# Graph attention layer: the order of VectorE and ScalarE in the first score steps, and the gates of the row gathers

## The edit

In steps 0 to 3 VectorE takes the source statistics of group s+2 ahead of the low part of side 1 of group s+1, and the first statistics of group 2 move into the step before. ScalarE normalises side 1 of group s+1 in one piece, behind the key copies and the high part of side 0, instead of in two halves between the key copies. From group 4 on, GpSimd starts the four destination gathers of a group behind the first half of K, not behind V of the same step; and the four source gathers behind the second transposes of the group three before (they end in that same step), not behind the first half of K in the step after. The constant `AHEAD` was 24, which is `EG - 1`, so what reads it is the same for the later steps.

```diff
-    FIRST, SETTLED, AHEAD = -2, 4, 24
+    FIRST, SETTLED = -2, 4
@@ gpsimd
                     elif g > XG and n == 0:
-                        pool.wait_ge(v_done, KD * (g - XG - 1) + KD)
+                        pool.wait_ge(k_done, 2 * (g - XG - 1) + 1)
                     elif XG < g < EG - 1 and n == GT:
-                        pool.wait_ge(k_done, 2 * (g - XG) + 1)
+                        pool.wait_ge(t_done[1], g + 1 - XG)
@@ vector
                     inverse_root(1)
+                    statistics(2, (0,))
                 elif s < SETTLED:
                     products(s)
                     low_part(s + 1, 0)
                     head_sums(s)
-                    if s == 0:
-                        statistics(2, (0,))
+                    statistics(s + 2, (1,))
                     low_part(s + 1, 1)
-                    statistics(s + 2, (1,))
                     inverse_root(s + 2)
                     statistics(s + 3, (0,))
-                elif s < AHEAD:
+                elif s < EG - 1:
...
-                elif s == EG - 1:
+                else:
@@ scalar
-                if SETTLED <= s < AHEAD:
+                if s >= SETTLED:
                     normalise(s + 1, 1, (0, 1, 2, 3))
                     root(s + 2)
-                elif 0 <= s < SETTLED:
-                    normalise(s + 1, 1, (0, 1))
                 key_copy(s, 0)
-                if -1 <= s < SETTLED:
+                if s == -1:
                     normalise(s + 1, 1, (2, 3))
                 key_copy(s, 1)
                 high_part(s + 1, 0)
-                if SETTLED <= s < AHEAD:
+                if 0 <= s < SETTLED:
+                    normalise(s + 1, 1, (0, 1, 2, 3))
+                if s >= SETTLED:
                     normalise(s + 2, 0, (0, 1, 2, 3))
```

## The computation

```python
h = relu(layernorm(x))                               # x: 50000 x 256
Q, K, V = h @ Wq, h @ Wk, h @ Wv                     # 8 heads of 32
scores = einsum('ehd,ehd->eh', Q[dst], K[src]) * SCALE    # 12500 edges
w = softmax of the scores over the edges of one dst
out = zeros.at[dst].add(V[src] * w)
out = layernorm(h + out @ Wo + bo)
out = layernorm(out + gelu(out @ w1 + b1) @ w2 + b2)
return x + out
```

## Where the time went without the edit

| | before |
|---|---|
| measured, median of 3 (lowest to highest) | 1663.91 us (1663.07 to 1664.6) |
| profiled execution, its own time | 1663.69 us |
| span of its trace | 1661.9 us |
| TensorE (PE) busy | 1598.9 us, 96% |
| VectorE (DVE) busy | 1511.2 us, 91% |
| ScalarE (ACT) busy | 1314.5 us, 79% |
| GpSimd (POOL) busy | 1270.7 us, 76% |

### Profiler output for the unedited kernel

How to read it: one execution, slowest core, us unless ns; L and a number is a source line. 1 busy time by engine, 2 the same in 40 slices (tenths; PEclk the granted TensorE clock), 3 DMA queues, 4 the chain that set the end, 5 groups by cost and what they waited for, 6 DMA issues and landing times.

```text
span 1661.9 us, 31044 instructions
## 1 busy us (share of the span) xinstructions
PE 1598.9 (96%) x10349; PEld 1438.5 (87%) x10349; DVE 1511.2 (91%) x4615; ACT 1314.5 (79%) x2419; POOL 1270.7 (76%) x1281
## 2 busy tenths in 40 slices
PE   5889999999989999999999999999999999999997
PEld 5778888866779999999999999999999999999997
DVE  5688889789469999999999999999999999999996
ACT  3677777545568888888888888888888888888884
POOL 7666764277678888888888888888888888888883
PEclk9999999999999999999999999999999999999999
DMA  5989695264367777777777777777777777777751
GB/s 177 346 302 358 231 334 214 57 191 125 121 119 176 169 180 172 179 176 174 176 171 177 168 182 174 178 175 171 176 170 180 171 180 176 175 174 171 174 131 66
DMA packets 95280, 303.91 MB, mean 183 GB/s; under 512 B 16236, under 2 KB 21834, under 8 KB 95120
## 3 DMA queue, kind: packets, MB, share of 16 engines
q0 software_dynamic: 42336, 138.54, 41.3%
q1 hardware_dynamic: 52784, 163.38, 28.2%
HBM read 134.61 MB, written 118.53 MB: 152 GB/s over the span
## 4 chain that ended last, share of the span: by engine, by line
PE 71%; DMA 1%; DVE 0%; issue 0%; POOL 0%; POOLq 0%; DVEq 0%
PE banks L979 34%; PE banks L968 32%; PE banks L954 5%; DMA vt<-agg_scratch 1%; POOL agg_scratch L1240 0%; DVE d_zx_stats L1105 0%; DVE d_zt_lo L1061 0%; DVE d_y_stats L1094 0%; POOLq L1337 0%; DVE vt L1086 0%; DVE d_zx_stats L1109 0%; DVEq L1337 0%; DVE d_zx_stats L1122 0%; DVE d_zx_stats L1117 0%; DVE d_zx_mv L1125 0%
## 5 line engine op out<-in xcount | busy, mean ns | idle before, releaser
L979 PE MATMUL banks<-d_w_hi,d_act_hi 128*128 128x256 f32 x1564 | 457.4, 292 | 0.0
L979 PE MATMUL banks<-d_w_lo,d_act_hi 128*128 128x256 f32 x1564 | 442.0, 283 | 0.0
L979 PE MATMUL banks<-d_w_hi,d_act_lo 128*128 128x256 f32 x1564 | 441.6, 282 | 0.0
L1176 ACT ACTIVATE vt<-vt,d_zx_nmr,d_zx_rstd 128x256 f32<-128x256 f32 x391 | 222.8, 594 | 149.0 <-POOL d_zx_nmr L1295 149.0
L968 PE MATMUL banks<-d_zt_hi,d_w_hi 128*128 128x512 f32 (+1 forms) x784 | 307.0, 392 | 3.4 <-DVE d_zt_lo L1061 3.3
L968 PE MATMUL banks<-d_zt_lo,d_w_hi 128*128 128x512 f32 (+1 forms) x784 | 306.6, 391 | 0.0
L968 PE MATMUL banks<-d_zt_hi,d_w_lo 128*128 128x512 f32 (+1 forms) x784 | 305.6, 390 | 0.0
L979 PEld LDWEIGHTS banks<-d_w_hi,d_act_lo 128*128 128x128 f32 x1564 | 298.9, 191 | 0.0
L979 PEld LDWEIGHTS banks<-d_w_hi,d_act_hi 128*128 128x128 f32 x1564 | 298.5, 191 | 0.0
L979 PEld LDWEIGHTS banks<-d_w_lo,d_act_hi 128*128 128x128 f32 x1564 | 297.9, 190 | 0.0
L1277 POOL TENSOR_TENSOR vt<-vt,d_g_row 128x1024 f32<-128x1024 f32 x98 | 289.3, 2952 | 2.9 <-ACT vt L1176 2.9
(11 more groups left out here) (167 smaller groups left out, 3552.5 us busy)
## 6 DMA issues: line engine op xcount, KB each, us to landing
agg_scratch<-vt SPq DMA_DIRECT2D x100, 512.0 KB
vt<-in_x SPq DMA_DIRECT2D x97, 512.0 KB, 4.2
vt<-agg_scratch POOLq DMA_DIRECT2D x97, 512.0 KB, 5.5
vt<-vt POOLq DMA_DIRECT2D x97, 512.0 KB, 7.5
out<-vt SPq DMA_DIRECT2D x97, 512.0 KB, 2.9
a_xd<-in_x,a_idx POOLq DMA_INDIRECT x98
a_xs<-in_x,a_idx POOLq DMA_INDIRECT x98
score_scratch<-a_score SPq DMA_DIRECT2D x98, 4.0 KB
```

The costliest lines, as they stand in the source:

```text
L979: ins = nc.tensor.matmul(Y[s % 2][:, j, :], a[:, c, j * P:(j + 1) * P], w[:, c, :], start=False, stop=(c == KF - 1 and w is w2_lo), skip_g ...
L1176: ins = nc.scalar.activation(zn[gz % 2][:, j, :], z[gz % ZR][:, j, :], ACT.Identity, bias=zx_nmr[:, at % NR, 0, j:j + 1], scale=zx_rstd[:, ...
```

## Expected

The prediction took TensorE's work per step plus the waits around it to bound the score stage. 10 to 11 us from early steps and 3 us from later ones made 13.5 us, giving 1650 us, range 1641 to 1659.

## Measured

New time over old: 0.9907, so faster.

| | before | after |
|---|---|---|
| median of 5 runs (lowest to highest) | 1663.83 us (1663.03 to 1664.6) | 1647.5 us (1646.99 to 1649.56) |
| profiled execution, its own time | 1663.69 us | 1649.52 us |
| span of its trace | 1661.9 us | 1647.7 us |

The ratio is 0.9907, with a 95% interval of 0.9892 to 0.9921: 16.3 us faster.

The account below looks back on a forecast made before the run.

Parts of the forecast that it names:

- 10 to 11 us from the early steps: Score stage, steps 1 to 3 being slow: new order saves 2.5 to 3 us in each of four steps.
- 3 us from the later ones: Later steps: gathers issue about 5 us earlier, most of VectorE's 12.0 us source-row waits go; 3 us counted.
- a chain through VectorE and ScalarE: Early steps' first transposes: TensorE waits 1.99 and 1.71 us behind low part, statistics, root and 2.08 us of normalising.
- The price of 2.5 to 3 us in each of four steps: Early score steps: the saving claimed per step from the new order, 10 to 11 us together.
- the estimated 11 us: Early score steps: the step length after the change, with TensorE bounding the step.
- The prediction's way to end slower: Gathers queue behind table fills, statistics delay K products: 1 us lost in each of 20 steps, about 1680 us; chance slower 0.06.
- alternate with short ones: Later score steps: claimed to alternate between 10.36 us and about 11.95 us, with six VectorE waits for source rows.
- The gain carried through, as forecast: Whole score stage is ahead of the messages, so its gain was to carry to the end: 13.5 us.

## Afterwards

### Why the prediction was right

The main causes of the 16.3 us are two, and they were measured apart. With the new order of steps 0 to 3 alone the kernel took 1654.56 us, with the new gates of the gathers alone 1655.74 us, against 1663.48 us without either, and each acts where the other does not. The forecast was 13.5 us, as 10 to 11 us from the early steps and 3 us from the later ones.

**Early steps: the forecast was 10 to 11 us, they gave 9.2.** The prediction said that TensorE waits at the first transposes for destination rows that come behind a chain through VectorE and ScalarE (low part, statistics, root, normalisation), and that putting the statistics ahead of the low part takes the chain off TensorE's path. That holds. The waits before, TensorE's and VectorE's between 27 and 85 us, and the one of step 4 from TensorE's timeline:

```profile
PE banks L423 <- ACT a_hd L349: 5.2, 3, 2.0
DVE a_prod L238 <- ACT a_ksb L310: 13.5, 8, 3.6
...
87.14 1.09 PE L423 MATMUL banks<-ident,a_hd 128*128 128x128 f32 x8 [1.46 <-ACT a_hd L349]
```

With VectorE's part of the new order alone (the statistics ahead of the low part; 1658.59 us) TensorE's wait for these rows, 6.6 us in steps 1 to 4, is gone, and step 4 ends 5.6 us earlier. ScalarE's part alone (the key copies and the high part ahead of the normalisation; 1659.82 us) gives 3.5 us and leaves that wait at 6.6 us. The largest wait of these steps in the list was another, VectorE's 13.5 us for the key copies, and its length was not its price: with VectorE's part alone 11.0 us of it remained while 5.6 us were saved, and ScalarE's part, which took it to 5.8 us, saved 3.5 us. How much of these 3.5 us the key copies gave, and how much the earlier high part, was not measured apart.

**The price of 2.5 to 3 us in each of four steps was too high.** Steps 0 to 4 gave 0.83, 3.21, 1.61, 2.01 and 1.55 us. Only step 1 reached the price, and part of it came from TensorE's clock, for which the prediction had no term. Before, the granted clock was 0.68 in step 1 from the first to the second transposes, right after the wait of 1.99 us. That stretch took 5.28 us without a wait, against 3.87 us net of the wait in step 2, where the clock was 1.00: about 1.4 us more. Nor did all steps come to the estimated 11 us. Steps 1 and 3 took 10.97 and 11.43 us, step 2 took 12.03 us, and step 4, which already has the later order, 13.44 us: TensorE waited there 1.05 us for a key copy and 1.40 us for the low part, much as before (0.9 and 1.39 us).

In step 2 VectorE stood 2.89 us before destination rows that had not landed; its products then began at 56.91 us, and the second transposes waited 0.77 us for the low part behind them. The prediction's way to end slower was of this kind: gathers that queue behind the table fills and hold up VectorE's products. VectorE waited 3.9 us for destination rows in the early steps. But with the new order and the old gates it waited as long (4.0 us), so this comes from the shorter steps, not from the earlier gathers; and step 2 is about 1 us longer than step 1, where the prediction put 1 us on each of 20 steps.

**Later steps: the forecast was 3 us, they gave 6.8. This is the term that was mis-sized.** The mechanism was right: the steps near 12 us were long because VectorE waited for source rows, 12.0 us in all, and 1.4 us of these waits are left. With the new gates alone none is left between 85 and 280 us, and steps 5 to 24 save 7.8 us. The long steps did not alternate with short ones, as the prediction read from two of them; four of steps 5 to 14 were near 12 us. The prediction counted a quarter of them, for two reasons: part hidden behind other work, and VectorE too full with the softmax from step 12 on. In steps 5 to 14 there were 10.3 us of these waits before, of which 1.4 us are left, and 5.9 us were saved, so the hidden part was about a third of what went: steps 6, 8, 11 and 14 went from 11.94, 12.18, 11.88 and 11.97 us to 10.63, 10.42, 10.34 and 10.41, which is 6.2 us; step 7 gave 0.3 back. From step 15 on there was little left to take: one wait of 1.7 us, in step 18, which fell from 11.44 to 10.42 us. Steps 15, 16, 17 and 19 to 21 keep their 10.8 to 12.4 us. VectorE is busy 61.85 us of the 67.65 from the end of step 14 to that of step 20, but that it sets the pace there is not shown.

**The total was met partly by luck.** The early term was 1 to 2 us too large and the later one 3.8 us too small. The two partly cancel, so 13.5 us came nearer to 16.3 than the later term by itself.

**The saving of the later steps needed both gates.** On top of the new order the last head sums (the end of the score stage) came 1.1 us earlier with the destination gate alone (1654.15 us, not clear of noise against the 1654.56), 2.8 us with the source gate alone (1652.14 us), and 7.8 us with both (1647.5 us). GpSimd issues one list of gathers. Each takes it 0.95 us, with 0.30 us between two, so eight take 10.0 us of a step of 10.4 us. That leaves little room to make up what it loses at a gate that is left; this reason is worked out from these times, and no run tests it by itself.

**The gain carried through, as forecast.** The last head sums come 16.04 us earlier and the kernel is 16.3 us faster. The profiled execution itself, 1649.52 us and at the upper end of the runs, gained 14.2 us: 2 us were lost in the scatters of the messages (the first starts 16.0 us earlier, the last 14.0 us), and why is open.

### What to carry to other kernels

Price a wait by the engine that sets the pace: the 13.5 us that VectorE waited for key copies looked twice the 6.6 us that TensorE waited for the normalised rows, but the edit that took off the 6.6 saved 5.6 us, and the one that took 7.7 off the 13.5 saved 3.5 us. Work that starts a long chain towards the next step belongs ahead of work that has slack. Where one engine issues a list of transfers behind several gates, look at its idle time as a whole: here lifting one gate moved much of that time to the other.

### What the runs showed of the hardware

Gathers landed much later while the DMA engines were full. In the kernel after, the four destination gathers of group 2 were issued by 28.45 us, and VectorE, which waited for them, read the rows at 31.21 us, 2.8 us later; the DMA engines were busy 37% of the stretch from 28 to 32 us. Those of group 4 were issued by 48.44 us (the last at 47.50, 0.94 us long), while the table fills ran, and VectorE could read the rows at 55.59 us, 7.1 us later. The timelines of VectorE and GpSimd in the kernel after:

```profile
31.21 1.40 DVE L202 BATCH_NORM_STATS2 a_stats<-a_xd 128x6 f32<-128x256 f32 x4 [0.97 <-DMA a_xd<-in_x,a_idx]
...
47.50 0.94 POOL L182 DMA_INDIRECT a_xd<-in_x,a_idx  x1 [0.30 <-issue]
...
55.59 1.41 DVE L202 BATCH_NORM_STATS2 a_stats<-a_xd 128x6 f32<-128x256 f32 x4 [2.89 <-DMA a_xd<-in_x,a_idx]
```

And the table by stretches (the engines' busy time, the granted clock, the DMA engines' share and GB/s), from 40 to 60 us of the same kernel:

```profile
40.00:60.00 20.00, 18.73 (x132) 16.64 (x132) 14.33 (x42) 15.60 (x32) 15.13 (x16) 1.00 0.99 350
```

The DMA engines were busy 99% of that stretch, at 350 GB/s. The Trainium skill, on the page "DMA: Bandwidth & Descriptors" (section on the anatomy of one DMA on the SWDGE path), gives a fixed cost of about 2.0 us and 436 GB/s for the bytes of a transfer that GpSimd issues; for a gather of 128 rows of 1 KB that makes an estimate of 2.3 us by the page. The 2.8 us of group 2 come near it; the 7.1 us of group 4, with the DMA engines full, do not.

The longest of the early waits of TensorE also showed in its clock. The same table for 48 to 52 us, first of the kernel before:

```profile
48.00:52.00 4.00, 4.00 (x14) 3.13 (x14) 3.23 (x5) 2.85 (x7) 3.08 (x4) 0.66 1.04 386
```

and of the kernel after:

```profile
48.00:52.00 4.00, 3.83 (x33) 3.61 (x32) 3.51 (x17) 1.94 (x6) 3.08 (x4) 1.00 1.03 369
```

Before, TensorE had stood for 1.99 us up to 46.42 us, and the granted clock of this stretch was 0.66, a mean of its levels of 1.2 and 2.4 GHz; TensorE then ran 14 instructions in it. After the change there is no such wait, the clock is 1.00, and 33 instructions run, though partly of smaller form. With the gates alone, where the wait stands at 1.98 us, the clock of the same stretch is 0.57; with ScalarE's part of the order alone, where it is 1.59 us, it is 1.00. The later waits of 1.71, 1.45 and 1.46 us before left it at 1.00 too (60 to 64, 72 to 76 and 84 to 88 us).
